# Attention scores from 32-row tiles of plain keys, two lanes interleaved, in place of block-diagonal keys

**Profile.** One profiled execution on the slowest core, in us unless ns is written; L12 is line 12 of the kernel. 1 busy time (PEld: TensorE's weight loads), 2 busy tenths in 40 slices (PEclk: granted clock), 3 DMA queues, 4 the chain that ended last, 5 costly groups with the idle time before them and its releaser, 6 DMA issues.

```text
span 808.6 us, 11825 instructions
## 1 busy us (share of the span) xinstructions
PE 645.0 (80%) x3681; PEld 451.4 (56%) x3681; DVE 437.0 (54%) x1216; ACT 355.6 (44%) x984; POOL 113.4 (14%) x192
## 2 busy tenths in 40 slices
PE   3888678799968887689958897998889799724956
PEld 2666446543456555458855576587557657523322
DVE  5868466400058684341285744484574448475445
ACT  2545376345415461023157852464785236323121
POOL 8705100000018000000040011001000100121000
PEclk9999898799989997599979995699999669957769
DMA  3307000012110000037100000000000000000000
GB/s 76 101 1 143 0 0 0 1 53 69 36 52 1 0 0 0 1 107 230 28 2 0 2 1 0 1 2 0 0 0 0 0 0 0 1 0 0 0 1 26
DMA packets 24387, 18.89 MB, mean 23 GB/s; under 512 B 3141, under 2 KB 20448, under 8 KB 24353
## 3 DMA queue, kind: packets, MB, share of 16 engines
q1 hardware_dynamic: 22189, 15.13, 6.3%
q0 software_dynamic: 896, 2.88, 1.8%
q10 hardware_dynamic: 1268, 0.46, 0.2%
HBM read 17.95 MB, written 0.52 MB: 23 GB/s over the span
## 4 chain that ended last, share of the span: by engine, by line
PE 58%; DVE 16%; ACT 12%; issue 7%; DVEq 3%; POOL 1%; DMA 1%; ACTq 1%; SPq 0%; POOLq 0%
PE ps L1670 4%; PE ps L1539 3%; PE ps L1787 3%; PE ps L1544 3%; PE ps L1525 3%; ACT probs L753 3%; ACT eo L753 3%; PE ps L1549 3%; PE ps L1483 3%; DVE negmax L1051 2%; PE ps L1509 2%; PE ps L1579 2%; PE ps L1516 2%; PE ps L1734 2%; PE ps L1663 2%
## 5 line engine op out<-in xcount | busy, mean ns | idle before, releaser
L510 POOL TENSOR_TENSOR guarded<-moments,eps 128x2 f32 (+1 forms) x36 | 7.4, 204 | 338.9 <-DVE moments L991 337.6
L1051 DVE TENSOR_REDUCE negmax<-ps 128x8 f32<-128x616 f32 x48 | 38.1, 794 | 21.8 <-PE ps L1516 16.8
L1483 PE MATMUL ps<-keys_bd,q 128*128 x128 | 41.1, 462 | 10.5 <-ACT probs L768 10.0
L1455 PE MATMUL ps<-ident,z 128*128 128x128 f32 x56 | 17.3, 374 | 37.0 <-DVE z L1003 18.6
L1327 DVE COPY eo<-ps 128x1024 f32 x4 | 4.9, 1224 | 71.2 <-PE ps L1675 71.2
L501 POOL TENSOR_TENSOR guarded<-moments,eps 128x2 f32<-128x2 f32 x20 | 3.9, 194 | 237.6 <-DVE moments L986 237.6
L1525 PEld LDWEIGHTS ps<-ident,eo 128*77 128x77 f32 (+1 forms) x256 | 28.7, 146 | 14.9 <-ACT eo L753 9.0
L1525 PE MATMUL ps<-ident,eo 128*77 128x128 f32 (+1 forms) x256 | 33.0, 276 | 4.8 <-ACT eo L753 4.8
L1525 PEld LDWEIGHTS ps<-ident,probs 128*77 128x77 f32 (+1 forms) x256 | 29.8, 148 | 12.0 <-ACT probs L753 6.6
L1483 PEld LDWEIGHTS ps<-keys_bd,q 128*128 128x128 f32 x128 | 24.5, 205 | 21.1 <-issue 15.4
L1525 PE MATMUL ps<-ident,probs 128*77 128x128 f32 (+1 forms) x256 | 33.7, 277 | 2.9 <-ACT probs L753 2.4
(11 more groups left out here) (361 smaller groups left out, 1628.6 us busy)
## 6 DMA issues: line engine op xcount, KB each, us to landing
probs<-in_L_ffn_W SPq DMA_DIRECT2D x16, 256.0 KB, 3.3
w1e<-in_L_ffn_w SPq DMA_DIRECT2D x8, 256.0 KB, 2.5
w2e<-in_L_ffn_w SPq DMA_DIRECT2D x8, 256.0 KB
w1e<-in_L_ffn_W SPq DMA_DIRECT2D x8, 256.0 KB, 2.9
w2e<-in_L_ffn_W SPq DMA_DIRECT2D x8, 256.0 KB
a_li<-in_L_xattn_a_li_w POOLq DMA_DIRECT2D x6, 256.0 KB, 6.6
x<-in_x SPq DMA_DIRECT2D x1, 512.0 KB, 4.6
a_wq<-in_L_xattn_a_wq POOLq DMA_DIRECT2D x2, 256.0 KB, 6.2
```

The lines of the kernel that those rows point to most:

```text
L1051: dve.tensor_reduce(per_head(negmax, l, hf), scores8(l, T), AX.X, ALU.max)\
L1455: pe.transpose(dst(l), src(l), ident[:, :]).then_inc(S[done], 1)
L1483: m = pe.matmul(bank(l, g)[:, 0:4 * TC], q[:, l, :], keys_bd[:, NL * i + l, h:h + 4, :], start=True, stop=True)
```

**Old kernel.**

| | before |
|---|---|
| median of 3 timed runs | 809.89 us (808.12 to 811.71) |
| profiled execution, span | 808.6 us |
| TensorE matmul busy | 645.0 us (80%), 3681 instructions |
| VectorE busy | 437.0 us (54%) |
| ScalarE busy | 355.6 us (44%) |
| GpSimd busy | 113.4 us (14%) |
| chain that ended last | TensorE 58%, VectorE 16%, ScalarE 12%, issue 7% |

**Task.**

```python
# layers 0 and 1: attention to the context, 16 heads of 8 channels ("context stages")
q = x @ Wq + bq; k = ctx @ Wk + bk; v = ctx @ Wv + bv
x = x + tanh(g) * (softmax(q_h @ k_h.T / sqrt(8)) @ v_h, heads joined) @ Wo + bo   # gate over all of it
# layer 2: two gated blocks, 16 heads of 32 channels: a1 (128 keys from x, causal mask after the
# softmax) and a2 (77 keys from the context), each followed by a GELU feed-forward part
a = softmax(q_h @ k_h.T * 32 ** -0.5)          # one 128 x 128 or 128 x 77 matrix for each head
o = a @ v_h, heads joined
x_out = x + o @ li1_w + li1_b
x_out = x_out + gelu(ln(x_out) @ li2_w + li2_b) @ li3_w + li3_b
```

**Patch.** Scores come from plain keys. A score matmul contracts only 32 rows: it takes rows 32j to 32j+32 of the queries as weights and the same rows of the keys as moving data, on a tile of TensorE of 32 rows. In the context stages the keys tile has four masked copies (one for each head of a group of four) in place of 16; in the blocks the keys are copied out of PSUM whole, one copy for each lane, by VectorE for lanes 0 and 2 and by ScalarE for lanes 1 and 3, and the clearing of the tile is gone. In the blocks a matmul now covers one head (128 or 77 columns) and not four. The scores of two lanes are issued together, and one lane of the pair does its second eight heads first (`half_of`), so that four matmuls in a row use four different row tiles and four different banks. The scores of a pair wait for both of its lanes. Two other things come along: the context stages' loop over the two groups is unrolled on TensorE, and the order of heads in the probabilities and the reciprocals follows the new assignment.

```diff
-        keys_bd = sb("keys_bd", [P, B, HA, TC])
+        arena = sb("arena", [P, 9 * B * P])
...
+        keys4 = bd_flat[:, 0:B * 4 * TC].rearrange("p (b i t) -> p b i t", b=B, i=4)
...
-        k_bd = bd_flat[:, 0:8192].rearrange("p (l g j t) -> p l g j t", l=NL, g=4, j=4)
+        k4 = bd_flat[:, 0:NL * HID].rearrange("p (l n) -> p l n", l=NL)
...
+        def half_of(hf, l):
+
+            return (hf + l) % 2
+
...
-        WAY = ([("score", 0, l) for l in LANES]
-               + [("turn", 0, 0), ("turn", 0, 1), ("score", 1, 0), ("turn", 0, 2), ("score", 1, 1), ("turn", 0, 3),
-                  ("score", 1, 2), ("turn", 1, 0), ("score", 1, 3), ("turn", 1, 1), ("turn", 1, 2), ("mix", 1, 0),
-                  ("turn", 1, 3), ("mix", 1, 1), ("mix", 1, 2), ("mix", 1, 3)])
+        WAY = ([("score", 0, 0), ("score", 0, 2), ("turn", 0, 0), ("turn", 0, 1), ("score", 1, 0), ("turn", 0, 2),
+                ("turn", 0, 3), ("score", 1, 2)] + [("turn", 1, l) for l in LANES] + [("mix", 1, l) for l in LANES])
...
         def pool_keys(pool, n):
 
             pool.wait_ge(S["keys_ready"], n + 1)
-            for h in range(HA):
-                pool.tensor_scalar(keys_bd[:, NL:B, h, :], kT[:, :].rearrange("p (b t) -> p b t", b=B)[:, NL:B, :],
-                                   head_mask[:, h:h + 1], None, ALU.mult).then_inc(S["bd_rest"], 1)
+            pool.wait_ge(S["wo_ready"], 1)
+            for i in range(4):
+                pool.tensor_scalar(keys4[:, NL:B, i, :], kT[:, :].rearrange("p (b t) -> p b t", b=B)[:, NL:B, :],
+                                   family[:, i:i + 1], None, ALU.mult).then_inc(S["bd_rest"], 1)
...
                 for l in (2 * p, 2 * p + 1):
                     act.wait_ge(S["k_psum"], at(BL[name], i, l))
-                    for j in (2, 3):
-                        e = act.activation(k_bd[DM * j:DM * (j + 1), l, :, j, 0:T], key_rows(l, j, T), ACT.Copy)
-                    e.then_inc(S["kbd_act"], 1)
+                    if l % 2:
+                        act.activation(k4[:, l, 0:4 * T], bank(l, 0)[:, 0:4 * T], ACT.Copy).then_inc(S["k_odd"], 1)
...
             act.wait_ge(S["unrouted_psum"], B)
-            for n in (0, 1):
-                act.activation(bd_flat[:, n * 4096:(n + 1) * 4096], 
-                               xqT[:, 0, 0:1].broadcast_to([P, 4096]), ACT.Copy).then_inc(S["kbd_zero"], 1)
-            act.wait_ge(S["kbd_zero"], 2)
...
         def dve_keys(dve, n):
 
             dve.wait_ge(S["keys_ready"], n + 1)
-            for h in range(HA):
-                dve.tensor_scalar(keys_bd[:, 0:NL, h, :], kT[:, :].rearrange("p (b t) -> p b t", b=B)[:, 0:NL, :],
-                                  head_mask[:, h:h + 1], None, ALU.mult).then_inc(S["bd_ready"], 1)
+            for i in range(4):
+                dve.tensor_scalar(keys4[:, 0:NL, i, :], kT[:, :].rearrange("p (b t) -> p b t", b=B)[:, 0:NL, :],
+                                  family[:, i:i + 1], None, ALU.mult).then_inc(S["bd_ready"], 1)
...
         def dve_block(dve, i, name, T):
             at_, bl = ATT[name], BL[name]
-            for l in LANES:
+            for l in (0, 2):
                 dve.wait_ge(S["k_psum"], at(BL[name], i, l))
-                for j in (0, 1):
-                    m = dve.tensor_copy(k_bd[DM * j:DM * (j + 1), l, :, j, 0:T], key_rows(l, j, T))
-                m.then_inc(S["k_ready"], 1)
+                dve.tensor_copy(k4[:, l, 0:4 * T], bank(l, 0)[:, 0:4 * T]).then_inc(S["k_ready"], 1)
...
         def pe_context_attention(pe, n):
 
-            pe.wait_ge(S["bd_ready"], HA * (n + 1))
+            pe.wait_ge(S["bd_ready"], 4 * (n + 1))
             pe.wait_ge(S["vals_ready"], n + 1)
             pe.wait_ge(S["wo_ready"], 2 + n)
-            with pe.Fori(0, GROUPS) as i:
+            for i in range(GROUPS):
...
-                def scores(hf, l):
-                    for g in (0, 1):
-                        h = 8 * hf + 4 * g
-                        m = pe.matmul(bank(l, g)[:, 0:4 * TC], q[:, l, :], keys_bd[:, NL * i + l, h:h + 4, :],
-                                      start=True, stop=True)
-                    m.then_inc(S["scores_psum"], 1)
-
-                pe.wait_ge(S["bd_rest"], i * HA + (HA * n + 1))
+                def scores(hf, first):
+                    for l in (first, first + 1):
+                        for side in (0, 1):
+                            g = 2 * half_of(hf, l) + side
+                            own = slice(DM * g, DM * (g + 1))
+                            m = pe.matmul(bank(l, side)[:, 0:4 * TC], q[own, l, :], keys4[own, NL * i + l, :, :],
+                                          start=True, stop=True)
+                        m.then_inc(S["scores_psum"], 1)
+
+                pe.wait_ge(S["bd_rest"], i * 4 + (4 * n + 1))
                 for step, hf, l in WAY:
                     if step == "score":
-                        pe.wait_ge(*((S["probsT_ready"], at(HALF[n][0], i, l)) if hf else
-                                     (S["q_ready"], at(ATT[n], i, l))))
+                        pe.wait_ge(*((S["probsT_ready"], at(HALF[n][0], i, l + 1)) if hf else
+                                     (S["q_ready"], at(ATT[n], i, l + 1))))
                         scores(hf, l)
...
-        def pe_scores(pe, hf, l, T):
-
-            for g in (2 * hf, 2 * hf + 1):
-                m = pe.matmul(bank(l, g % 2)[:, 0:4 * T], q4[l][:, g * P:(g + 1) * P], k_bd[:, l, g, :, 0:T],
-                              start=True, stop=True)
-            m.then_inc(S["scores_psum"], 1)
+        def pe_scores(pe, hf, first, T):
+
+            for g in range(4):
+                for l in (first, first + 1):
+                    for side in (0, 1):
+                        j = 2 * half_of(hf, l) + side
+                        own = slice(DM * j, DM * (j + 1))
+                        m = pe.matmul(bank(l, side)[:, g * T:(g + 1) * T], q4[l][own, g * P:(g + 1) * P],
+                                      k4[own, l, g * T:(g + 1) * T], start=True, stop=True)
+                    if g == 3:
+                        m.then_inc(S["scores_psum"], 1)
...
                 if step == "score":
                     if hf == 0:
-                        pe.wait_ge(S["k_ready"], at(BL[name], i, l))
-                        pe.wait_ge(S["kbd_act"], at(BL[name], i, l))
-                        pe.wait_ge(S["v_ready"], at(BL[name], i, l))
+                        pe.wait_ge(S["k_ready"], at((BL[name][0] // 2, NL), i, l // 2))
+                        pe.wait_ge(S["k_odd"], at((BL[name][0] // 2, NL), i, l // 2))
+                        pe.wait_ge(S["v_ready"], at(BL[name], i, l + 1))
                     else:
-                        pe.wait_ge(S["probsT_ready"], at(HALF[name][0], i, l))
+                        pe.wait_ge(S["probsT_ready"], at(HALF[name][0], i, l + 1))
                     pe_scores(pe, hf, l, T)
```

More of the change, by code:

```diff
@@ L140, in build_program @@
         kT = sb("kT", [P, B * TC])
-        bd_flat = keys_bd[:, :, :, :].rearrange("p b h t -> p (b h t)")
+        bd_flat = arena[:, :]
+        keys4 = bd_flat[:, 0:B * 4 * TC].rearrange("p (b i t) -> p b i t", b=B, i=4)
         slotsT = bd_flat[:, 0:4096].rearrange("p (e b s) -> p e b s", e=EX0, b=B)
@@ L279, in build_program @@
             "moments_ready", "var_guarded", "rstd_ready", "normed", "inner_normed",
-            "zT_psum", "zT_ready", "yT_ready", "q_psum", "q_ready", "k_psum", "k_ready", "v_psum", "v_ready",
+            "zT_psum", "zT_ready", "yT_ready", "q_psum", "q_ready", "k_psum", "k_ready", "k_odd", "v_psum", "v_ready",
             "scores_psum", "negmax_ready", "shift_ready", "probs_ready", "probsT_psum", "probsT_ready",
-            "summed", "kbd_act", "kbd_zero", "wo_ready",
+            "summed", "wo_ready",
             "mixed_psum", "recip_ready", "recipT_psum", "recipT_ready", "mixed_ready", "proj_psum", "x_updated",
@@ L730, in dve_route @@
                     .then_inc(S["slot_of_ready"], 1)
-        def key_rows(l, j, T):
-            return ps[DM * j:DM * (j + 1), 2 * l, 0:4 * T].rearrange("p (g t) -> p g t", g=4)
         def act_tables(act, function):
@@ L745, in act_evacuate, with act_exp @@
                     .then_inc(S[done], 1)
-        def act_exp(act, turn, i, hf, T, scale):
+        def act_exp(act, name, i, hf, T, scale):
+            turn = HALF[name][hf]
             for l in LANES:
@@ L751, in act_exp @@
                 for h in range(8):
-                    n = 8 * hf + h
+                    n = 8 * half_of(hf, l) + h
                     e = act.activation(probs_of[hf][:, l, h * T:(h + 1) * T],
@@ L825, in act_block @@
                 for hf in (0, 1):
-                    act_exp(act, HALF[name][hf], i, hf, T, SCM)
+                    act_exp(act, name, i, hf, T, SCM)
             else:
@@ L1027, in per_head, with dve_max @@
         def per_head(tile, l, hf):
-            return tile[:, l, 8 * hf:8 * hf + 8].rearrange("p (b h) -> p b h", b=2)
```

(36 more changed lines are left out.)

**Effect.** The edit cost 3.1% of the run time.

The changed kernel takes 835.11 us (median of 4 runs, 831.5 to 837.21) against 810.62 us for the kernel before on the same chip: ratio 1.031, 95% interval 1.028 to 1.035. It is slower by 24.5 us, and outside the range that was given.

What follows compares the result with a forecast made beforehand. Bound by VectorE's softmax loop with ScalarE's moves and score matmuls in the context stages and a2, by ScalarE's exponentials in a1. Waits of 21.4 us less 14 us saved: 7.4 us slower, 817 us, range 801 to 832.

Steps and rivals of the forecast that it cites:

- The masked key copies: Three quarters of VectorE's masked key copies removed, 13.2 us in all, nearly all on the path; 8.5 us counted as saved.
- Row tiles run side by side: Score matmuls on row tiles overlap as 32-column tiles do: about 0.75 us for two lanes, against 1.30 us for one.
- The pair wait: Second-half scores wait for both lanes: about 3.2 us late in total per context group, 12.8 us over four groups.
- Half clock: Upward risk: TensorE's 0.50 clock lasting longer into the softmax with fewer full-row matmuls; no size given.
- the quicker first scores: At the start of each softmax, shorter score time for a pair of lanes gives 4 us over eight softmaxes.
- a2, 4.3 us each: Two groups of a2, with 32 short matmul instructions a pair, lose some 4.3 us each to the wait.
- a1 hides the wait: In a1 the exponentials on ScalarE set the pace, so the wait for both lanes hides behind them.
- The strongest other side: VectorE's backlog and shorter scores absorb most stalls; a third of 21.4 us stays, 803 us; chance of faster 0.30.

**Why the prediction was wrong.**

The forecast was slower, 817 us in a range of 801 to 832; the measured time is 835.1 us against 810.6 us. The direction was right, and so was the main cause of the loss: the second-half scores of two lanes wait for both lanes. In the six softmaxes of the context stages and a2 the time from the first to the last maximum grew by 24.4 us, where the forecast had 21.4 us; the smaller keys tile gave back only 10.4 us. What the forecast lacked is a price for TensorE at half clock. TensorE now has less than half of its score time left (42.9 us busy in place of 93.7) and longer waits, and its mean granted clock fell from 0.875 to 0.814.

The runs separate the two. Below is the first group of the second context stage, in us, with the granted clock behind it:

| kernel | query matmul to first output projection | output projections |
|---|---|---|
| before (full-row scores, one lane at a time) | 27.48 (0.94) | 5.67 (1.00) |
| the change (32-row tiles, two lanes together) | 31.54 (0.78) | 8.85 (0.60) |
| the change, TensorE kept busy by added matmuls | 31.60 (0.95) | 5.66 (1.00) |
| 32-row tiles, one lane at a time | 32.20 (0.68) | 5.66 (1.00) |
| 32-row tiles, one lane at a time, TensorE kept busy | 27.13 (1.00) | 5.66 (1.00) |

With TensorE kept busy, undoing the pairs takes 4.5 us off the softmax; 0.9 us of that is added work in front of the first pair. With one lane at a time, keeping TensorE busy takes 5.1 us off it. So each of the two alone makes the softmax 4 to 5 us longer, and together they cost no more there. With pairs, VectorE is held up by the wait, and the half clock shows only in the pair's own scores and behind the softmax, in the output projections. For the whole kernel, over the kernel before on the same chip: the change was 24.5 us slower, without the pairs 19.5 us, with the pairs but TensorE kept busy 20.9 us, with both undone 7.0 us. That last one had lost 8.0 us in a2's first group alone.

Point by point; stretches are those of the profiled executions, in which the change was 21.2 us longer (forecast 7.4):

- **The masked key copies, 8.5 us saved.** Right, a little low: the first context stage began 6.2 us earlier, and from the combining of the first experts to the second stage's first query matmul it took 10.0 us in place of 14.2, 4.2 us less: 10.4 us.
- **Row tiles run side by side, a pair in about 0.75 us.** Right at full clock: 0.80 us for the eight instructions of a pair. In the change the first pair of the group above took 1.41 us at a clock of 0.50 and the second 1.10 us at 0.67. Less time on TensorE was counted as a gain only.
- **The pair wait, 3.2 us for each context group.** The mechanism was right, and the size too (the start times that it was worked out from give 3.0 us). At full clock a step from pair to pair took 4.19 us in place of 2.52 us, 3.3 us for two. In the change the four groups lost 15.0 us, with some steps at half clock, against 12.8 us.
- **Half clock, named only as a way upwards, with no price.** This was the step that failed. The four context groups together were to lose 10.8 us (12.8 less the quicker first scores) and lost 24.2 us, and the largest part of the difference is time at half clock that the forecast had at nothing: 6.3 us in the output projections of two groups (8.7 and 8.9 us in place of 5.7 us), 1.6 us in the second groups, where the first maximum came 0.8 us later after the query matmul and not sooner (3.29 us at 0.50, 2.5 us before), and up to 0.6 us in each step from pair to pair (4.78 us against 4.19 us). The kernel before already showed 0.50 granted over 16 us in which TensorE was busy throughout, in a2's projections, so that half clock on busy work was no remote case. Why the clock falls in the projections stays open: the mixing right in front of them ran at 1.00, and the kernel with single lanes and TensorE kept busy lost it there in two of four groups too (8.6 and 8.7 us).
- **Not in the forecast: the order of the mixing.** The new order puts the mixing of all lanes behind the last transposes. From the last maximum to the first output projection it took 8.93 us in place of 8.28 us, 2.6 us over four groups.
- **a2, 4.3 us each.** Near: from first to last maximum its two softmaxes grew by 5.4 and 4.0 us. How much of it is the clock stays open: the first group took 77.4 us in the change, 77.6 us with added matmuls, and 78.3 us with single lanes, where the maxima were 3.84 us apart with TensorE as the limit. So in a2 the 32-row tiles without pairs were no faster either.
- **a1 hides the wait.** This failed too. Its first maxima came 7.0 us sooner over two groups, more than was counted, but from the first maximum to the end of the mixing it took 32.8 and 31.9 us in place of 27.8 us, 9.1 us more; in each group the exponentials stood still twice, 0.9 to 1.4 us each time. In all, a1 grew by 2.5 us where a gain of some 2 us was counted. With pairs of block-diagonal scores it took 18.0 us longer in two groups.
- **The strongest other side, 803 us, if VectorE's backlog absorbs the stalls.** There was no backlog: in all six softmaxes the stalls went through to the last maximum.

The page "TensorE: Matmul & The Clock Gate" of the Trainium skill, section "HAM oscillation — how this bites in real kernels", advises, for a matmul kernel that waits for its DMAs, restructuring the loop so that the PE stays warm. This case agrees as far as the clock goes: idle gaps of 2.4 to 3.4 us in front of the scores went with a granted clock of 0.73 over the group, and matmuls added in such gaps with 0.96. The same page says in "Part 1: The HAM clock gate" that the default is throttled and that activity releases it. Read as busy time this does not agree: with the pairs undone and nothing added, the clock stayed at 0.50 over 11.14 us in which TensorE was busy without a gap with 32-row scores and transposes, and the group took 40.2 us, where the same loop at full clock, with full-row matmuls added, took 35.1 us.

That the unrolled loop on TensorE plays a part was not tried by itself; the kernel with single lanes and TensorE kept busy has it too, and its context group is shorter than that of the kernel before (35.1 against 35.6 us).

**What to carry to other kernels.**

When a faster matmul frees an engine that wasn't the limit, price what half clock would do to everything else on it. Take the loop's matmuls at half clock and see whether their sum passes the pace of the limiting engine: here 3.25 us for a lane against 2.24 us, which is what held up the kernel with single lanes. Then add the matmuls on the path outside the loop, which cost the change 6.3 us. Joining two lanes' work to fill an array puts the later lane's wait in front of the earlier lane; where the loop has 0.19 us of slack, as here, that wait is paid in full. Before such a change, look in the stretch for the granted clock as well as the busy share.

**What the runs showed of the hardware.**

- Four 32-row score matmuls in four row tiles and four banks ran side by side: eight instructions of 308 columns took 0.80 us at full clock, about as long as the four of a single lane on two row tiles (0.79 us). Sixteen took 1.32 us at full clock, where sixteen full-row ones took 5.00 us at a granted clock of 0.86.
- TensorE's clock stayed at 0.50 while it was busy all of 11.14 us with 32-row matmuls on two row tiles and transposes. With full-row matmuls of 308 columns added, six in the first half of the softmax and one for each lane in the second, it stayed at 1.00 in the same loop.
- Adding ten matmuls to each of six softmaxes took 12.4 us off the kernel with single lanes (828.7 to 816.3 us). With pairs, twelve added ones took it from 835.1 to 830.1 us, which is not clear of the noise.
- The same output projections took 5.7 us at a granted clock of 1.00 and 8.9 us at 0.60, busy throughout in both cases.
